# A selective state-space layer on 8 cores: two PSUM banks for u*B, linear pieces in the loop, and all of the quantisation in the head

## The chip, the cores and the metric

One Trainium2 chip, 8 cores, each with one half of one of four sequences. The time is that of the slowest core, in device microseconds. The engines are TensorE (PE, with its weight loads as PEld), VectorE (DVE), ScalarE (ACT), GpSimd (POOL) and SyncE (SP).

## What is computed

For x of (4, 1024, 256), float32, with xn = layernorm(x):

```
xc    = silu(causal depthwise conv of 4 taps over xn + conv_b)
delta = softplus(xc Wd^T + bd);  B = xc Wb^T;  C = xc Wc^T        (16 states)
h_n(t) = exp(A_n delta(t)) h_n(t-1) + delta(t) xc(t) B_n(t);   y = sum_n h_n C_n
gate  = sigmoid(xn Wg^T + bg)
w     = clip(round(kernel / s), -8, 7) * s,   s = max|kernel| / 7
out   = x + (y * gate) Wo^T + bo + xn w + bias + (xn a) b
```

## The kernel before

A core has 512 tokens of its own (MAIN, T = 512) and the 512 before them (PREFIX, in reverse order, zeros in the first half of a sequence). Channels lie on the partitions in two halves h of 128; tokens come in four tiles of 128. The prefix is not scanned: its final state is the sum over its tokens of exp, u and B (`start_state`, L619), which gives the value at which the scan of the own tokens begins. Every engine has its own instruction list written out by hand, with semaphores between them, so the order of the lines is the order on the engine.

Head: TensorE warms up with bf16 products (`keep_busy`, WARM_UPS), makes the low-rank product ab (`ab_ps`), transposes xn, makes the convolution of half 0 (`convolve`, L758), the projections for delta, B and C, and turns u = delta * xc to tokens. VectorE makes the convolution of half 1 (`convolve_prefix`, `convolve_main`), sums of the prefix's delta (`prefix_steps`), u (`main_u`), and the quantisation of the 256x256 kernel, whose first steps (`q_hi`, `q_val`, `q_lo`) are GpSimd's: `quantise_residual` (L675) ahead of `prefix_steps`, and `quantise_rest` (L687: round, clip, scale and add ab into `Wff`) after `times_b_first`, ahead of state 0. ScalarE does silu, softplus and exponentials and copies out of PSUM.

State loop, n from 0 to 15. GpSimd: `times_b` (u times B in token layout, or B on a diagonal for two of the tiles), `times_u` (prefix exponentials times u). ScalarE: for state n-1 the products with C (`times_c`, four of L471), every second time one piece of `times_b_last`, and two exponentials for state n+3. VectorE: two `start_state`, two scans. TensorE for each n: b of state n+1 broadcast into bank 0 (`fill_b`), u*B turned to channels (`turn_ub(n, h)`, index i = 2n + h, in a ring of RING = 3 banks 1 to 3; it waits until scan i - RING is done), the scans' results turned to tokens (`turn_states`, banks 4 and 5), and their products with C turned back and added over all states (`sum_states`, banks 6 and 7). Both gate products stand near states 0 and 1 in banks 6 and 7, ahead of the first sum.

The part xn w + (xn a) b (`linear`, L843) is made for token tiles 0 and 1 in states 13 and 14, in bank 0 ahead of `fill_b`; ScalarE copies it out (`linear_sb`), GpSimd adds it to `xb`. For tiles 2 and 3 it is left in banks 3 and 1 near the end, where the output product (`project_out`) is added. TensorE's loop and end before:

```
for n in range(STATE - 1):
    if FIRST_LINEAR <= n: ... linear(n - FIRST_LINEAR, linear_ps); turn_ub(n + 1, 1); fill_b(n + 1)
    else:                 fill_b(n + 1); turn_ub(n + 1, 1)
    ...  sum_states(n - 1, 0 and 1);  turn_states(n, 0 and 1);  turn_ub(n + 2, 0)
linear(2); turn_states(15, 0); sum_states(14, 0); sum_states(14, 1); sum_states(15, 0)
turn_states(15, 1); linear(3); sum_states(15, 1)
```

## Time and profile before

| | us |
|---|---|
| median of 3 runs (112.99 to 113.21) | 113.08 |
| the profiled execution | 113.41 |
| its span, core 0 | 111.9 |
| busy: PE / PEld / DVE / ACT / POOL | 103.5 / 81.1 / 88.5 / 79.4 / 77.0 |
| output products (L947) in the chain of waits | 3.47 |

The span runs from the first to the last instruction of the slowest core. In a timeline a row is a group of instructions that follow one another: its start, its length, engine, line, operation, what it writes and reads, how many, and in brackets the idle time of the engine before it and what ended that. Starts on ScalarE and VectorE can lie before the end of the row before, as operations are pipelined. An f32 product counts as two records.

### The profile page before, as it was taken

What the parts mean: (1) busy time and instruction counts of PE and PEld (TensorE: products, weight loads), DVE (VectorE), ACT (ScalarE), POOL (GpSimd) and SP (SyncE); (2) the same over time, 40 slices, a digit from 0 to 9 for tenths busy, and PEclk for the clock granted to TensorE, in tenths of its full rate; (3) what the DMA queues carried; (4) which work ended last, traced back from release to release, by engine and by line L of the source; (5) the groups of instructions that cost most, each with busy time, mean ns of one, the idle gap of its engine ahead of it and who ended that gap; (6) DMA issues with size and microseconds to landing.
All of it is one profiled execution on the core that took longest, in us unless ns stands there. A gap on an engine that the chain in (4) does not pass through costs nothing.

```text
span 111.9 us, 2520 instructions; the slowest of 8 cores (109.9 to 111.9 us)
## 1 busy us (share of the span) xinstructions
PE 103.5 (93%) x672; PEld 81.1 (73%) x672; DVE 88.5 (79%) x163; ACT 79.4 (71%) x136; POOL 77.0 (69%) x107
## 2 busy tenths in 40 slices
PE   3999997999987999999999999999999999998970
PEld 1334654444586846998999989989999899978750
DVE  0086677797979887899999999999999976796350
ACT  0066545149695999999999999999999992553200
POOL 3009306780809499999999999999999999920000
PEclk9999999999996569999999999999999999999999
DMA  1889400000000000000000000000000000000013
GB/s 50 221 192 322 104 11 3 0 0 0 3 0 9 0 0 0 0 6 0 0 3 6 0 0 0 0 9 0 0 0 9 0 0 0 0 6 0 0 63 125
DMA packets 3756, 3.19 MB, mean 28 GB/s; under 512 B 912, under 2 KB 3600, under 8 KB 3744
## 3 DMA queue, kind: packets, MB, share of 16 engines
q1 hardware_dynamic: 2656, 2.23, 7.0%
q10 hardware_dynamic: 1088, 0.81, 2.7%
q8 instruction: 6, 0.10, 0.3%
q14 instruction: 6, 0.05, 0.1%
HBM read 2.51 MB, written 0.52 MB: 27 GB/s over the span
## 4 chain that ended last, share of the span: by engine, by line
PE 88%; issue 4%; ACT 2%; DVE 1%; POOL 0%; ACTq 0%; DVEq 0%; POOLq 0%
PE banks L876 13%; PE banks L865 12%; PE banks L828 11%; PE banks L885 9%; PE banks L831 8%; PE banks L801 7%; PE banks L767 6%; PE banks L782 6%; PE banks L839 4%; PE banks L947 3%; PE banks L791 2%; PE banks L846 2%; PE banks L854 2%; PE banks L813 1%; PE banks L891 1%
## 5 line engine op out<-in xcount | busy, mean ns | idle before, releaser
L360 POOL TENSOR_TENSOR exps<-exps,u 128x1024 f32<-128x1024 f32 (+1 forms) x18 | 38.7, 2154 | 3.9 <-ACT exps L461 3.9
L648 DVE TENSOR_TENSOR_SCAN hist<-exps,h,banks 128x512 f32<-128x512 f32 (+1 forms) x32 | 38.2, 1233 | 0.5 <-DVE exps L625 0.5
L461 ACT ACTIVATE exps<-steps,a_col 128x1024 f32<-128x1024 f32 x32 | 36.8, 1263 | 0.0
L471 ACT ACTIVATE hc_tok<-banks,bc_tok 128x256 f32<-128x256 f32 x64 | 27.1, 599 | 6.4 <-PE banks L865 6.4
L625 DVE SCALAR_TENSOR_TENSOR exps<-exps,prefix_counts_sb,banks 128x512 f32<-128x512 f32 x32 | 22.6, 740 | 3.8 <-PE banks L801 3.8
L876 PE MATMUL banks<-ident_sb,hc_tok 128*128 128x128 f32 x128 | 18.3, 276 | 1.0 <-ACT hc_tok L471 0.4
L865 PE MATMUL banks<-ident_sb,hist 128*128 128x128 f32 x128 | 17.0, 273 | 0.1
L828 PE MATMUL banks<-b_diag,u_tok 128*128 128x128 f32 x112 | 17.1, 275 | 0.0
L876 PEld LDWEIGHTS banks<-ident_sb,hc_tok 128*128 128x128 f32 x128 | 13.9, 141 | 3.9 <-issue 2.9
L865 PEld LDWEIGHTS banks<-ident_sb,hist 128*128 128x128 f32 x128 | 14.5, 140 | 1.1 <-issue 1.1
L828 PEld LDWEIGHTS banks<-b_diag,u_tok 128*128 128x128 f32 x112 | 14.9, 191 | 0.1
L831 PE MATMUL banks<-ident_sb,ub_tok 128*128 128x128 f32 x72 | 13.8, 289 | 0.0
L375 POOL TENSOR_SCALAR ub_tok<-u_tok,bc_tok 128x256 f32<-128x256 f32 x23 | 11.4, 508 | 0.8 <-ACT u_tok L508 0.8
L885 PE MATMUL banks<-warm 128*128 128x512 bf16 x34 | 10.2, 469 | 1.7 <-POOL warm L308 1.7
L801 PE MATMUL banks<-ident_sb,bp_tok 128*128 128x128 f32 x64 | 10.1, 283 | 0.9 <-ACT bp_tok L505 0.8
L372 POOL TENSOR_SCALAR b_diag<-ident_sb,bc_tok 128x128 f32<-128x128 f32 x28 | 10.4, 391 | 0.0
L831 PEld LDWEIGHTS banks<-ident_sb,ub_tok 128*128 128x128 f32 x72 | 9.8, 152 | 0.8 <-issue 0.8
L885 PEld LDWEIGHTS banks<-warm 128*128 128x128 bf16 x34 | 3.9, 116 | 7.2 <-issue 5.2
L801 PEld LDWEIGHTS banks<-ident_sb,bp_tok 128*128 128x128 f32 x64 | 7.6, 142 | 1.3 <-issue 1.3
L782 PE MATMUL banks<-xc,WdT 128*128 128x512 f32 x16 | 7.3, 597 | 0.7 <-ACT xc L443 0.7
L767 PE MATMUL banks<-xn,taps 128*128 128x512 f32 x16 | 7.4, 597 | 0.2 <-issue 0.2
L551 DVE BATCH_NORM_STATS2 stats<-x_tok 128x6 f32<-128x256 f32 x8 | 2.8, 411 | 5.8 <-DMA x_tok<-x 5.8
(105 smaller groups left out, 117.7 us busy)
## 6 DMA issues: line engine op xcount, KB each, us to landing
x_tok<-x SPq DMA_DIRECT2D x2, 256.0 KB, 6.0
x_tok<-x ACTq DMA_DIRECT2D x2, 256.0 KB, 6.2
kern_sb<-kern ACTq DMA_DIRECT2D x1, 256.0 KB, 8.3
WdT<-wd_t SPq DMA_DIRECT2D x1, 256.0 KB, 8.2
bias_sb<-bias SPq DMA_DIRECT2D x1, 256.0 KB, 8.0
WgT<-wg_t SPq DMA_DIRECT2D x1, 256.0 KB, 7.9
WoT<-wo_t SPq DMA_DIRECT2D x1, 256.0 KB, 8.2
out<-xn_tok SPq DMA_DIRECT2D x1, 256.0 KB, 2.9
```

Source lines behind the costliest of these rows:

```text
L360: nc.gpsimd.tensor_tensor(eu, eu, u[:, PREFIX, halves], ALU.mult).then_inc(eu_ready, halves.stop - halves.start)
L461: nc.scalar.activation(exps[:, n % EXPS, h].rearrange("p c t -> p (c t)"), steps[:, h].rearrange("p c t -> p (c t)"), ACT.Exp, scale=a_col ...
L471: ins = nc.scalar.activation(hc_tok[:, n % 2, tt], hT_ps[:, tt], ACT.Identity, scale=bc_tok[:, tt, STATE + n:STATE + n + 1])
L625: nc.vector.scalar_tensor_tensor(out=eu, in0=eu, scalar=prefix_counts[:], in1=b_ps, op0=ALU.mult, op1=ALU.mult, accum_out=h0[:, n, h:h + 1 ...
L648: nc.vector.tensor_tensor_scan(hist_slot(n)[:, h, tok], decays(n, h)[:, tok], ub_ps(i)[:, tok], start, ALU.mult, ALU.add).then_inc(scanned, 1)
L767: ins = nc.tensor.matmul(conv_ps(c), taps[:, k], conv_tokens(c, h, k), start=(k == 0), stop=(k == TAPS - 1))
L801: ins = nc.tensor.transpose(b_ps[:, tt * P:(tt + 1) * P], bp_tok[:, tt, n:n + 1].broadcast_to([P, P]), ident[:])
L828: nc.tensor.matmul(ub_ps(i)[:, tt * P:(tt + 1) * P], u_tok[:, tt, h * P:(h + 1) * P], b_diag[:, n % TOKS, tt], start=True, stop=True)
L831: ins = nc.tensor.transpose(ub_ps(i)[:, tt * P:(tt + 1) * P], ub_tok_slot(n)[:, tt, h * P:(h + 1) * P], ident[:])
L865: ins = nc.tensor.transpose(hT_ps[:, tt, h * P:(h + 1) * P], hist_slot(n)[:, h, tt * P:(tt + 1) * P], ident[:])
L876: ins = nc.tensor.matmul(y_ps(j)[:, h, t * P:(t + 1) * P], hc_tok[:, n % 2, 2 * j + t, h * P:(h + 1) * P], ident[:], is_transpose=True, st ...
L885: nc.tensor.matmul(banks[:, bank], warm[:, 0:P], warm[:], start=True, stop=True)
```

## The change

- RING 3 to 2: u*B has banks 1 and 2. In the loop `turn_ub(n + 1, 0)` now stands after the sums of state n-1 and before `turn_states(n)`, `turn_ub(n + 1, 1)` after it.
- Bank 3 holds the linear part of token tiles 0 and 1: four products (`linear(tt, h)`), one in each of states 9 to 12, and stays there until `project_out` is added. The copies into `linear_sb` and GpSimd's two additions are gone. Tiles 2 and 3 have banks 0 and 1, and stand after `turn_states(15, 1)` and after `sum_states(15, 0)`.
- Quantisation: clip, round and scale go to GpSimd, three linked operations between the prefix's u and `times_u(0)`. VectorE only adds ab into `Wff`, ahead of `times_b_first`, and waits for `quantised` there.
- The convolution of half 0 of the own tokens is made on TensorE for the first 256 tokens alone; for the other 256, ScalarE makes the last tap and VectorE the other three (`late_acc`), and silu of that half comes in two pieces.
- The copy of B of the prefix (`bp_tok`) goes from ScalarE to VectorE, `project_bp` before `turn_u`; the first half of u_tok is copied before `times_b_first` has read it, and tiles 0 and 1 of that step read the copy. ab is copied later on ScalarE. 27 warm-ups for 32.

```diff
     COLS = TAPS + 3 + STATE
-    WARM_UPS = 32
+    WARM_UPS = 27
     ACT_TILES = [0, 2] + [1 - n % 2 for n in range(2, STATE)]
...
     TOKS = 3
-    RING = 3
+    RING = 2
+    FIRST_LINEAR = 9
     PAIRS = TT // 2
     PT = T // PAIRS
+    LATE = T // 2
...
     OUT_TILES = [2, 1, 1]
-    COPIED = 2
-    FIRST_LINEAR = STATE - 1 - COPIED
     W = HALVES * D
...
         u_tok_ps = lambda j: banks[:, 6 + j]
-        out_tile = lambda tt: banks[:, (0, 0, 3, 1)[tt], (tt == 1) * D:((tt == 1) + 1) * D]
-        linear_ps = banks[:, 0, 0:D]
+        out_tile = lambda tt: banks[:, (3, 3, 0, 1)[tt], (tt == 1) * D:((tt == 1) + 1) * D]
         conv_ps = lambda c: banks[:, 4 + c]
...
                                         ALU.mult).then_inc(u_ready[PREFIX], 1)
+            pool.wait_ge(residual_ready, 1)
+            link(nc.gpsimd.tensor_scalar(q_val[:], q_val[:], -QMAX - 1.0, QMAX, ALU.max, ALU.min))
+            link(nc.gpsimd.tensor_scalar(q_val[:], q_val[:], 1.0, ROUND, ALU.mult, ALU.add))
+            nc.gpsimd.tensor_scalar(q_val[:], q_val[:], -ROUND, s_q, ALU.add, ALU.mult).then_inc(quantised, 1)
             for h in range(HALVES):
...
             nc.gpsimd.tensor_tensor(xb[:], x_tok[:, MAIN], bias[:, 0].unsqueeze(1).broadcast_to([P, TT, D]),
-                                    ALU.add).then_inc(xb_link, 1)
-            for tt in range(COPIED):
-                pool.wait_ge(linear_copied, tt + 1)
-                pool.wait_ge(xb_link, 1)
-                nc.gpsimd.tensor_tensor(xb[:, tt], xb[:, tt], linear_sb[:, tt], ALU.add).then_inc(xb_ready, 1)
+                                    ALU.add).then_inc(xb_ready, 1)
...
             normalise(MAIN, range(TT // 2))
+            act.wait_ge(ab_done, 1)
+            nc.scalar.copy(ab_sb[:], ab_ps).then_inc(ab_copied, 1)
             def silu(c, h):
-                if h == 0:
+                if c == MAIN and h == 0:
+                    act.wait_ge(conv_done, 2)
+                    nc.scalar.activation(xc[:, c, 0, 0:T - LATE], conv_ps(c)[:, 0:T - LATE], ACT.Silu,
+                                         bias=col(CONV_B, 0))
+                    act.wait_ge(late_done, 1)
+                    nc.scalar.activation(xc[:, c, 0, T - LATE:T], late_acc[:], ACT.Silu).then_inc(xc_ready, 1)
+                elif h == 0:
                     act.wait_ge(conv_done, c + 1)
...
             last_taps(MAIN)
+            act.wait_ge(xt_ready[1], 1)
+            nc.scalar.activation(late_acc[:], xT_ps(MAIN, 0)[:, T - LATE:T], ACT.Identity, bias=col(CONV_B, 0),
+                                 scale=col(TAP + PAD, 0)).then_inc(late_last_tap, 1)
             silu(MAIN, 1)
...
             state_exps(0, 1)
-            act.wait_ge(bp_done, 1)
-            nc.scalar.copy(bp_tok[:], bp_tok_ps).then_inc(bp_ready, 1)
-            for j in reversed(range(PAIRS)):
-                act.wait_ge(ub_first, 2 * (PAIRS - j))
-                nc.scalar.copy(u_tok[:, 2 * j:2 * j + 2].rearrange("p t d -> p (t d)"), u_tok_ps(j)
-                               ).then_inc(u_tok_ready, 1)
+            act.wait_ge(u_turned, 2)
+            nc.scalar.copy(u_tok[:, 0:2].rearrange("p t d -> p (t d)"), u_tok_ps(0)).then_inc(u_tok_ready, 1)
+            act.wait_ge(ub_first, 2)
+            nc.scalar.copy(u_tok[:, 2:4].rearrange("p t d -> p (t d)"), u_tok_ps(1)).then_inc(u_tok_ready, 1)
             act.wait_ge(u_tok_ready, PAIRS)
...
                 dve.wait_ge(bc_ready, 1)
-                for j in reversed(range(PAIRS)):
-                    dve.wait_ge(u_turned, PAIRS - j)
-                    for t in range(2):
-                        nc.vector.tensor_scalar(ub_tok_slot(0)[:, 2 * j + t], u_tok_ps(j)[:, t * D:(t + 1) * D],
-                                                bc_tok[:, 2 * j + t, 0:1], None, ALU.mult).then_inc(ub_first, 1)
+                dve.wait_ge(u_turned, 1)
+                for tt in (2, 3):
+                    nc.vector.tensor_scalar(ub_tok_slot(0)[:, tt], u_tok_ps(1)[:, (tt - 2) * D:(tt - 1) * D],
+                                            bc_tok[:, tt, 0:1], None, ALU.mult).then_inc(ub_first, 1)
+                dve.wait_ge(u_tok_ready, 1)
+                for tt in (0, 1):
+                    nc.vector.tensor_scalar(ub_tok_slot(0)[:, tt], u_tok[:, tt], bc_tok[:, tt, 0:1], None,
+                                            ALU.mult).then_inc(ub_first, 1)
...
+            dve.wait_ge(late_last_tap, 1)
+            for k in range(PAD):
+                s = PAD - k
+                ins = nc.vector.scalar_tensor_tensor(out=late_acc[:], in0=xT_ps(MAIN, 0)[:, T - LATE - s:T - s],
+                                                     scalar=col(TAP + k, 0), in1=late_acc[:],
+                                                     op0=ALU.mult, op1=ALU.add)
+                if k < PAD - 1:
+                    link(ins)
+                else:
+                    ins.then_inc(late_done, 1)
+
             steps_done = [0]
...
                                                              op0=ALU.mult, op1=ALU.add))
-                quant_link_to(nc.vector.scalar_tensor_tensor(out=q_val[:], in0=q_res[:], scalar=s_inv, in1=q_val[:],
-                                                             op0=ALU.mult, op1=ALU.add))
-
-            def quantise_rest():
-                quant_link_to(nc.vector.tensor_scalar(q_val[:], q_val[:], ROUND, -ROUND, ALU.add, ALU.add))
-                quant_link_to(nc.vector.tensor_scalar(q_val[:], q_val[:], -QMAX - 1.0, QMAX, ALU.max, ALU.min))
-                dve.wait_ge(ab_copied, 1)
-                nc.vector.scalar_tensor_tensor(out=Wff[:].rearrange("p h d -> p (h d)"), in0=q_val[:], scalar=s_q,
-                                               in1=ab_sb[:], op0=ALU.mult, op1=ALU.add).then_inc(wff_ready, 1)
+                nc.vector.scalar_tensor_tensor(out=q_val[:], in0=q_res[:], scalar=s_inv, in1=q_val[:],
+                                               op0=ALU.mult, op1=ALU.add).then_inc(residual_ready, 1)
...
                                     ALU.mult).then_inc(bc_ready, 1)
+            dve.wait_ge(bp_done, 1)
+            nc.vector.tensor_copy(bp_tok[:], bp_tok_ps).then_inc(bp_ready, 1)
+            dve.wait_ge(quantised, 1)
+            dve.wait_ge(ab_copied, 1)
+            nc.vector.tensor_tensor(Wff[:].rearrange("p h d -> p (h d)"), q_val[:], ab_sb[:],
+                                    ALU.add).then_inc(wff_ready, 1)
             times_b_first()
-            quantise_rest()
             dve.wait_ge(rest_loaded, 16 * 2)
...
                     pe.wait_ge(pads_ready, 1)
+                width = T if c == PREFIX else T - LATE
                 for k in range(TAPS):
-                    ins = nc.tensor.matmul(conv_ps(c), taps[:, k], conv_tokens(c, h, k),
+                    ins = nc.tensor.matmul(conv_ps(c)[:, 0:width], taps[:, k], conv_tokens(c, h, k)[:, 0:width],
                                            start=(k == 0), stop=(k == TAPS - 1))
...
-            def linear(tt, into):
-                pe.wait_ge(wff_ready, 1)
-                for h in range(HALVES):
-                    ins = nc.tensor.matmul(into, own_tokens(MAIN, h)[:, tt * P:(tt + 1) * P], Wff[:, h],
-                                           start=(h == 0), stop=(h == HALVES - 1 and tt < COPIED))
-                if tt < COPIED:
-                    ins.then_inc(linear_done, 1)
+            def linear(tt, h):
+                nc.tensor.matmul(out_tile(tt), own_tokens(MAIN, h)[:, tt * P:(tt + 1) * P], Wff[:, h],
+                                 start=(h == 0 and tt != 1), stop=False)
...
             project_bc()
+            project_bp()
             turn_u()
-            project_bp()
             pe.wait_ge(bp_ready, 1)
...
             project_gate(0)
-            turn_ub(1, 0)
             for n in range(STATE - 1):
-                if FIRST_LINEAR <= n:
-                    pe.wait_ge(h0_ready, HALVES * (n + 1))
-                    linear(n - FIRST_LINEAR, linear_ps)
-                    turn_ub(n + 1, 1)
-                    fill_b(n + 1)
-                else:
-                    fill_b(n + 1)
-                    turn_ub(n + 1, 1)
-                if n == 0:
-                    project_gate(1)
+                fill_b(n + 1)
                 if n > 0:
...
                         sum_states(n - 1, j)
+                turn_ub(n + 1, 0)
+                if n == FIRST_LINEAR:
+                    pe.wait_ge(wff_ready, 1)
+                if FIRST_LINEAR <= n < FIRST_LINEAR + 2 * HALVES:
+                    linear((n - FIRST_LINEAR) // HALVES, (n - FIRST_LINEAR) % HALVES)
                 for j in range(PAIRS):
                     turn_states(n, j)
-                if n + 2 < STATE:
-                    turn_ub(n + 2, 0)
-            pe.wait_ge(scanned, HALVES * (STATE - 1))
-            linear(2, out_tile(2))
+                turn_ub(n + 1, 1)
+                if n == 0:
+                    project_gate(1)
             turn_states(STATE - 1, 0)
...
             sum_states(STATE - 2, 1)
+            turn_states(STATE - 1, 1)
+            for h in range(HALVES):
+                linear(2, h)
             sum_states(STATE - 1, 0)
-            turn_states(STATE - 1, 1)
-            linear(3, out_tile(3))
+            for h in range(HALVES):
+                linear(3, h)
             pe.wait_ge(wo_loaded, 16)
```

## Rows read from the trace of the kernel before

**Rows 1.** The view of the cores: span and mean granted TensorE clock.

```profile
core 0: 111.9 us, clock 0.969
...
core 6: 110.2 us, clock 1.000
```

**Rows 2.** Timeline of ScalarE: start, length, operation, count [idle before], states 5 to 13.

```profile
64.58 1.69 ACT L471 ACTIVATE hc_tok<-banks,bc_tok 128x256 f32<-128x256 f32 x4
...
68.08 1.71 ACT L471 ACTIVATE hc_tok<-banks,bc_tok 128x256 f32<-128x256 f32 x4
...
71.99 1.74 ACT L471 ACTIVATE hc_tok<-banks,bc_tok 128x256 f32<-128x256 f32 x4
...
90.33 1.86 ACT L471 ACTIVATE hc_tok<-banks,bc_tok 128x256 f32<-128x256 f32 x4
...
94.62 1.57 ACT L471 ACTIVATE hc_tok<-banks,bc_tok 128x256 f32<-128x256 f32 x4 [2.17 <-PE banks L865]
```

**Rows 3.** The chain of waits in order of time: start, length, what.

```profile
38.73 2.96 PE banks L839 x4
...
77.14 0.90 PE banks L876 x8
78.03 0.87 PE banks L865 x8
78.91 0.45 PE banks L828 x4
79.35 0.22 PE banks L831 x2
79.57 0.44 PE banks L801 x4
...
90.96 0.86 PE banks L846 x4
...
100.77 0.41 PE banks L865 x2
...
105.03 3.47 PE banks L947 x16
```

**Rows 4.** Busy time by stretch, TensorE: stretch, length, busy, granted clock, DMA share, GB/s.

```profile
34.00:36.00 2.00, 1.23 (x9) 0.57 0.00 0
```

**Rows 5.** Timeline of TensorE, the last eleven warm-ups.

```profile
8.83 2.54 PE L885 MATMUL banks<-warm 128*128 128x512 bf16 x11
```

**Rows 6.** Timeline of VectorE, 24 to 37 us.

```profile
24.11 1.58 DVE L679 SCALAR_TENSOR_TENSOR q_res<-q_hi,sc,q_res 128x512 f32<-128x512 f32 x1
25.86 0.75 DVE L682 SCALAR_TENSOR_TENSOR q_res<-q_lo,sc,q_res 128x512 f32<-128x512 f32 x1 [0.17 <-DVE q_res L679]
...
30.18 1.51 DVE L704 TENSOR_TENSOR u<-steps,xc 128x512 f32<-128x512 f32 x2
...
32.79 1.66 DVE L634 TENSOR_SCALAR ub_tok<-banks,bc_tok 128x256 f32<-128x256 f32 x4 [0.58 <-PE banks L813]
...
35.19 1.30 DVE L689 TENSOR_SCALAR q_val<-q_val 128x512 f32<-128x512 f32 x1
```

**Rows 7.** Timeline of GpSimd, 23 to 36 us.

```profile
23.48 1.66 POOL L354 TENSOR_TENSOR q_lo<-q_val,q_hi 128x512 f32<-128x512 f32 x1 [0.21 <-POOL q_val L351]
27.90 2.49 POOL L381 TENSOR_TENSOR u<-prefix_delta,xc 128x512 f32<-128x512 f32 x2 [2.76 <-ACT prefix_delta L448]
33.52 2.68 POOL L360 TENSOR_TENSOR exps<-exps,u 128x512 f32<-128x512 f32 x2 [3.12 <-ACT exps L461]
```

**Rows 8.** Timeline of ScalarE, ahead of state 0's products.

```profile
36.92 0.91 ACT L480 ACTIVATE ub_tok<-u_tok,bc_tok 128x256 f32<-128x256 f32 x2
...
45.26 1.57 ACT L471 ACTIVATE hc_tok<-banks,bc_tok 128x256 f32<-128x256 f32 x4 [0.21 <-PE banks L865]
```

**Rows 9.** Timeline of all engines at the end.

```profile
101.28 0.84 ACT L471 ACTIVATE hc_tok<-banks,bc_tok 128x256 f32<-128x256 f32 x2 [0.57 <-PE banks L865]
...
102.26 0.63 PE L876 MATMUL banks<-ident_sb,hc_tok 128*128 128x128 f32 x4 [0.21 <-ACT hc_tok L471]
```

22 lines of the change are left out of this document (8 added, 14 removed).

## The prediction

> **What bounds the kernel now.** First the spans of the cores [rows 1]: the slowest cores are those whose TensorE clock fell; core 0 is followed here (span 111.9 us; its run took 113.41 us, 1.5 more than the span; the median of the runs shown is 113.08). Then ScalarE's timeline in the state loop [rows 2]. Call S(n) the start of the four multiplications by C of state n (`times_c`, L471). S(5) = 64.58, S(6) = 68.08, S(7) = 71.99: steps of 3.50 and 3.91, in turn (3.91 where a `times_b_last` is made too), without an idle mark until 90.33. So ScalarE paces states 0 to 12. At S(13) it has waited 2.17 us. Third the chain of waits [rows 3]: TensorE is in it all along, but its work of one state is 0.90 (sum) + 0.87 (turn states) + 2 x 0.67 (turn u*B) + 0.44 (fill b) = 3.55, less than ScalarE's mean 3.70; it is close behind. The 2.17 comes from a linear piece in front of state 14: 0.86 on TensorE, a wait until ScalarE has copied it out of bank 0, and only then b is filled, for which VectorE stands. Two such states stretch the end: from S(12) = 90.33 to the last sum, 105.03, are 14.70 us. Last the clock [rows 4]: half rate from about 34.3 (0.57 as a mean of 34 to 36), so the first gate product took 2.96 [rows 3] and not 2 x 0.86.
>
> **Head: what arrives earlier.** Five warm-ups less at 2.54/11 = 0.23 [rows 5] save 1.1 us at most on TensorE; `ab` and the transposes follow at once, so all up to `convolve_main` comes about 1.06 earlier (xn_tok is ready before). The main convolution of half 0 loses half its columns, 1.7 us of TensorE. That work goes to VectorE: three 256-column operations; a linked 512-column one takes 0.75 [rows 6] and some 0.1 for its link, of which 0.27 are the other 256 columns, so 0.57 each, the last 0.4: 1.5 us. `quantise_residual` then starts at 23.27 - 1.06 + 1.54 = 23.75. The 1.58 us of L679 [rows 6] was a wait: it ended 0.55 after GpSimd's q_lo (25.14, [rows 7]), where L682 takes 0.75; now q_lo ends at 24.1 and the four steps take 4 x 0.85, to 27.0. The softplus of the prefix comes at about 26.4, so VectorE is late now, by 0.6: `prefix_steps` 27.15 to 29.4.
>
> **Head: where it is lost.** L689 [rows 6] tells the same as L679: 1.30 us, ending 0.3 after GpSimd's `times_u` pair (36.20) [rows 7]. All of these read only SBUF on VectorE. I take it that such an operation and a GpSimd operation exclude each other, and who waits gets the next turn (the pair L360 took 2.68 against 2.49 of L381 [rows 7]). Then, in the new order:
> - GpSimd's prefix u waits for L684 and runs 27.0 to 29.45 (2.49). Its three new steps of quantisation take about 0.65 each with 0.2 between (bounds: 0 where hidden wholly, as its 3.1 us of idle before 33.52 [rows 7] would allow, to 2.3).
> - They alternate with VectorE's two products for u (1.51 for the pair [rows 6]): VectorE 29.45 to 30.15 and 30.8 to 31.5, GpSimd 30.15 to 30.8, 31.5 to 32.15, 32.3 to 33.0.
> - GpSimd goes on with `times_u(0, 0)` at 33.05, since the exponentials, 2.1 earlier than today with the projections that they wait for, are ready by 31.4. VectorE, waiting for `quantised` at 33.1, finds it running: the addition into Wff (0.75, a two-input operation like L682) comes at 34.25 to 34.95. Queued behind it are `times_b_first` and start_state(0).
> - Two pieces of `times_b_first` at 0.415 (1.66/4 [rows 6]) end at 35.8; only then may ScalarE copy the second half of u_tok, done at 36.5, and begin `times_b_last(1)` at 36.64, against 36.92 [rows 8].
>
> So a head that is 1.06 to 2.2 us earlier on TensorE and ScalarE hands ScalarE's chain only **0.28**. The 0.21 that S(0) waited [rows 8] may go as well: S(0) = 44.7 to 44.8. For S(1) TensorE counts: from the start of turn_states(0) to hist turned for state 1 are 0.87 + 0.44 (u*B, state 1, second half) + 1.72 (gate) + 0.44 + 0.90 + 0.67 + 0.44 + 0.29 = 5.8 us. TensorE has had nothing from 33.2 to 36.8 and then runs at half rate as before for some time: u*B of state 0 1.8, gate 3.0 to 3.4, fill 0.4 to 0.9, one u*B: turn_states(0) at 43.0 to 43.7. S(1) = 49.1 (ScalarE's own step) to 49.5; before, 64.58 - 2 x (3.50 + 3.91) = 49.76, a step of 4.5 with the second gate in it. I take **-0.4**.
>
> **Loop: two banks.** Before, the sum of state n-1 stood behind turn_ub(n+1, 1) and directly ahead of turn_states(n). Now turn_ub(n+1, 0) stands between them. The ring that this closes is S(n), last product, sum, turn_ub, turn_states(n+1, 0), S(n+1). Two multiplications take 0.84 and TensorE starts 0.14 after them [rows 9]; two more are 0.72: 1.70; where ScalarE came without a pause they end 0.16 later (1.71 [rows 2] against 1.57 after a wait [rows 8]). Then 0.45 + 0.67 + 0.44 + 0.29 = 1.84 (0.29 is TensorE's end to ScalarE's start: two turned tiles from 100.77, 0.22, and 101.28 [rows 3, 9]). Ring: 3.54 after a pause, 3.70 without one. The step of 3.91 covers it, that of 3.50 doesn't: 0.19 in every second state, S(1) to S(8): **+0.8**. Bounds: 0, and 0.5 a state if VectorE's half rows come late too. fill_b has more slack than before, VectorE's own 3.7 us a state stays.
>
> **Loop: linear pieces.** In states 9 to 12 one f32 product with 256 columns, 0.43, stands in the same ring: 3.97 a state, 15.9 for four, against 90.33 - S(8), or 2 x (3.50 + 3.91) = 14.8: **+1.1**. Bounds: 0.2 (if only its excess over TensorE's idle time counts once) and 1.7.
>
> **End.** Gone are the two linear pieces of 0.86, their copies on ScalarE and the waits for bank 0; states 13 to 15 run at VectorE's 3.7. From S(12), by the steps above: last u*B of state 13 at +1.1, scans of state 13 done +2.3, of state 14 +6.1; of state 15 the first halves +8.9 (turn_ub(15, 1) at +8.2), the last +10.3. turn_states(15, 1) ends at +10.65, but linear(2) 0.86, sum 0.45, linear(3) 0.86, sum 0.45 now follow it: +13.3, where both linear pieces lay before in VectorE's and ScalarE's time. 14.70 becomes 13.3: **-1.4**. The output products and stores are as before.
>
> **Sum.** -0.4 + 0.8 + 1.1 - 1.4 = +0.1 on 111.9; the GpSimd additions of linear_sb that go lie beside other work, 0. On a run of 113.41 that is 113.5, on the median 113.2; the rounding down of each wait speaks for the other direction, as cores that lost most to the clock set today's time and a part of that (core 6 is 1.7 faster [rows 1]) may come back. I take **113.0 us**.
>
> A page bears on the lock that I read from L679 and L689. The Trainium skill, "SBUF — State Buffer", section "Who interferes with whom", says that a VectorE instruction with two SBUF inputs contends with a GpSimd one that reads SBUF, and that the one that issued first holds the pair for its whole length. The trace agrees with 1.58 against 0.75 us; without that rule the sum would be that of rival 1.
>
> **Rivals.**
> 1. The quantisation really hides. If GpSimd's three steps fit before VectorE's products, or Wff is written before `times_u(0, 0)` starts, ScalarE's chain comes 1.3 to 1.6 earlier. For it: GpSimd's 3.1 us idle [rows 7]. Against it: the prefix u is itself held back by L684. 113.0 - 1.4 = 111.6. Chance 0.27.
> 2. The ring of two banks doesn't bind, because sums start from an earlier piece or ScalarE's products end sooner: the +0.8 and half of the +1.1 go: 111.8. Chance 0.10.
> 3. Slower: TensorE's half rate lasts beyond turn_states(0). After 3.6 us without work it is entered in full, and the second gate then costs 3.4 and not 1.7, with sum and turns doubled. It decides from turn_states(0) later than 43.35 (49.15 - 5.8): from there each microsecond goes to S(1) and to the end. +1 to +2.5, I price it 1.4: 114.4. For it: [rows 4]; against it: in the trace the clock returned during the first gate product or soon after. Chance 0.2.
> 4. The new warm-up count leaves the clock down in the first stage: some us on the convolutions. TensorE has work without a gap from the warm-ups on, so this is within rival 3's chance.
>
> **How the numbers follow.** Forecast 113.0 (112.5 to 113.6) 0.43, rival 1 0.27, rival 2 0.10, rivals 3 and 4 0.20. 0.2% is 0.23 us, about what a measurement can tell from no change. Faster: 0.37 + 0.43 x 0.25 = 0.47. Same: 0.19. Slower: 0.20 + 0.43 x 0.32 = 0.34. Range 111.3 to 114.4: it takes in rivals 1 and 2 and half of rival 3.
>
> **What would show it.** Right: Wff's addition starting at the end of the first `times_u` and about 1 us after `quantised`; `times_b_last(1)` at 36 to 37; idle marks on L471 at every second state, at each of states 9 to 12, steps of 3.97 there; no long stall of VectorE at 14; from S(12) to the last sum 13.3. Wrong: `times_b_last(1)` before 36; steps of 3.50 kept; or S(1) later than 50.

## The result

The changed kernel took 113.80 us (median; 113.35 to 114.43), the kernel before 113.12 beside it on the same chips: ratio 1.0056, interval 1.0035 to 1.0077. It is 0.56% slower; 113.0 was forecast, 0.8 too low. One execution was profiled: 113.59 us, with the cores below. Medians of before differ between the groups of runs below, since each group had its own chip and its own runs of before; so ratios, here and below, are the numbers to compare. They leave out executions in the chip's slower state, which makes them rest on 8 of 12 runs for the pair from PSUM, 4 of 6 for the three banks and 2 of 7 for the first better version, while the medians are those of all runs.

The cores of the changed kernel, span and mean granted clock (before: [rows 1]):

```profile
core 2: 111.5 us, clock 0.954
...
core 4: 112.0 us, clock 0.954
core 5: 112.0 us, clock 0.985
core 6: 110.3 us, clock 0.969
```

So the profiled span grew by 0.1 only, as summed. Over all ten runs the slowest of the eight spans had a median of 112.3 (before, in the larger groups of its runs below: 111.7 to 111.9). The profiled execution was a mild one; that is the first thing to see. The clock is the second: before, three of eight cores kept it at 1.000, now every core falls somewhere between 30 and 42 us.

Timeline of ScalarE, core 5 (start, length, operation, count, idle before), against [rows 2, 8, 9]:

```profile
36.09 0.59 ACT L516 COPY u_tok<-banks 128x512 f32<-128x512 f32 x1 [2.80 <-DVE ub_tok L637]
36.82 0.91 ACT L486 ACTIVATE ub_tok<-u_tok,bc_tok 128x256 f32<-128x256 f32 x2
...
44.84 1.54 ACT L477 ACTIVATE hc_tok<-banks,bc_tok 128x256 f32<-128x256 f32 x4
...
49.32 1.58 ACT L477 ACTIVATE hc_tok<-banks,bc_tok 128x256 f32<-128x256 f32 x4
...
52.87 1.57 ACT L477 ACTIVATE hc_tok<-banks,bc_tok 128x256 f32<-128x256 f32 x4
...
56.80 1.58 ACT L477 ACTIVATE hc_tok<-banks,bc_tok 128x256 f32<-128x256 f32 x4
...
75.42 1.57 ACT L477 ACTIVATE hc_tok<-banks,bc_tok 128x256 f32<-128x256 f32 x4
...
79.40 1.57 ACT L477 ACTIVATE hc_tok<-banks,bc_tok 128x256 f32<-128x256 f32 x4
...
83.37 1.57 ACT L477 ACTIVATE hc_tok<-banks,bc_tok 128x256 f32<-128x256 f32 x4 [0.33 <-PE banks L876]
...
91.37 1.58 ACT L477 ACTIVATE hc_tok<-banks,bc_tok 128x256 f32<-128x256 f32 x4 [0.37 <-PE banks L876]
...
100.98 0.84 ACT L477 ACTIVATE hc_tok<-banks,bc_tok 128x256 f32<-128x256 f32 x2 [0.94 <-PE banks L876]
```

The first two rows are the second copy of u_tok and `times_b_last(1)`. The others are S(0), S(1), S(2), S(3), S(8), S(9), S(10), S(12) and the first half of state 15, where S(n) is the start of the four products with C of state n. The steps are 3.55 and 3.93 in states 1 to 7 where they were 3.50 and 3.91, and 3.97 on average where a linear piece is made: 75.42 to 91.37 are 15.95 for four. `hc_tok` of 4 tiles ends in 1.57 instead of 1.7; I read from it that ScalarE has short pauses now, which the view doesn't mark in most states. The chain of waits runs through TensorE in every state, a linear product standing in it:

```profile
80.84 0.90 PE banks L887 x8
81.74 0.45 PE banks L843 x4
82.41 0.43 PE banks L859 x2
82.84 0.87 PE banks L876 x8
```

The head, core 5: VectorE, then GpSimd:

```profile
23.69 0.74 DVE L695 SCALAR_TENSOR_TENSOR q_res<-q_hi,sc,kern_sb 128x512 f32<-128x512 f32 x1
...
29.23 1.77 DVE L715 TENSOR_TENSOR u<-steps,xc 128x512 f32<-128x512 f32 x2
...
33.61 1.60 DVE L731 TENSOR_TENSOR Wff<-q_val,ab_sb 128x512 f32<-128x512 f32 x1 [1.59 <-POOL q_val L386]
35.13 0.86 DVE L637 TENSOR_SCALAR ub_tok<-banks,bc_tok 128x256 f32<-128x256 f32 x2
```

```profile
29.51 2.26 POOL L384 TENSOR_SCALAR q_val<-q_val 128x512 f32<-128x512 f32 x1
31.94 0.62 POOL L385 TENSOR_SCALAR q_val<-q_val 128x512 f32<-128x512 f32 x1 [0.16 <-POOL q_val L384]
32.74 0.69 POOL L386 TENSOR_SCALAR q_val<-q_val,sc 128x512 f32<-128x512 f32 x1 [0.18 <-POOL q_val L385]
33.40 2.93 POOL L360 TENSOR_TENSOR exps<-exps,u 128x512 f32<-128x512 f32 x2
```

The addition into Wff (L731) waited 1.59 us for GpSimd's last step and then took 1.60 instead of 0.75, because `times_u(0, 0)` had begun 0.2 before it. Two products of `times_b_first` (L637) stand behind it, and ScalarE's second copy of u_tok waited 2.80 us for them. Behind that TensorE has nothing to do for 3.85 us, and its clock is at half for the first gate product; the end of VectorE's work follows in the third fence.

```profile
36.89 1.36 PE L846 MATMUL banks<-ident_sb,ub_tok 128*128 128x128 f32 x8 [3.85 <-DVE ub_tok L641]
38.04 3.33 PE L854 MATMUL banks<-xn,WgT 128*128 128x512 f32 x4
...
43.38 1.88 PE L854 MATMUL banks<-xn,WgT 128*128 128x512 f32 x4
```

```profile
99.58 0.75 DVE L655 TENSOR_TENSOR_SCAN hist<-exps,h,banks 128x256 f32<-128x256 f32 x1 [0.16 <-PE banks L846]
100.63 1.39 DVE L655 TENSOR_TENSOR_SCAN hist<-exps,hist,banks 128x256 f32<-128x256 f32 x2 [0.31 <-DVE hist L655]
```

### The profile page after: what moved, and what is told of

Same layout as the page of the kernel before. It is cut to its first block, busy times and chain, and to the rows that moved or that the text cites. A ratio compares the mean times of both kernels' runs of the same rounds, so it can differ in the third digit from the quotient of the medians.

```text
span 112.0 us, 2505 instructions; the slowest of 8 cores (110.3 to 112.0 us)
## 1 busy us (share of the span) xinstructions
PE 99.3 (89%) x667; PEld 79.1 (71%) x667; DVE 88.9 (79%) x165; ACT 79.5 (71%) x135; POOL 78.9 (70%) x108
## 3 DMA queue, kind: packets, MB, share of 16 engines
HBM read 2.51 MB, written 0.52 MB: 27 GB/s over the span
## 4 chain that ended last, share of the span: by engine, by line
PE 65%; DVE 9%; ACT 8%; issue 8%; POOL 5%; DVEq 0%; ACTq 0%; POOLq 0%
PE banks L887 13%; PE banks L843 11%; PE banks L876 11%; PE banks L896 8%; PE banks L846 5%; PE banks L816 5%; ACT exps L467 4%; PE banks L784 3%; PE banks L955 3%; PE banks L859 3%; POOL q_val L384 2%; DVE conv_acc L611 2%; DVE hist L655 1%; POOL exps L360 1%; POOL u L381 1%
## 5 line engine op out<-in xcount | busy, mean ns | idle before, releaser
L655 DVE TENSOR_TENSOR_SCAN hist<-exps,h,banks 128x512 f32<-128x512 f32 (+1 forms) x32 | 39.3, 1241 | 3.2 <-PE banks L846 2.8
L467 ACT ACTIVATE exps<-steps,a_col 128x1024 f32<-128x1024 f32 x32 | 35.3, 1164 | 0.0
L477 ACT ACTIVATE hc_tok<-banks,bc_tok 128x256 f32<-128x256 f32 x64 | 25.3, 482 | 6.4 <-PE banks L876 6.4
L846 PE MATMUL banks<-ident_sb,ub_tok 128*128 128x128 f32 x72 | 13.2, 278 | 3.8 <-DVE ub_tok L641 3.8
L846 PEld LDWEIGHTS banks<-ident_sb,ub_tok 128*128 128x128 f32 x72 | 9.0, 143 | 4.1 <-issue 4.1
L375 POOL TENSOR_SCALAR ub_tok<-u_tok,bc_tok 128x256 f32<-128x256 f32 x23 | 10.9, 482 | 0.6 <-ACT u_tok L516 0.6
L896 PE MATMUL banks<-warm 128*128 128x512 bf16 x29 | 9.1, 480 | 1.7 <-POOL warm L308 1.7
L816 PE MATMUL banks<-ident_sb,bp_tok 128*128 128x128 f32 x64 | 9.6, 273 | 0.0
L896 PEld LDWEIGHTS banks<-warm 128*128 128x128 bf16 x29 | 3.3, 117 | 6.6 <-issue 5.1
L799 PEld LDWEIGHTS banks<-xc,WdT 128*128 128x128 f32 x16 | 2.9, 189 | 4.9 <-issue 4.9
```

The lines of the kernel that those rows point to most:

```text
L375: ins = nc.gpsimd.tensor_scalar(ub_tok_slot(n)[:, tt], u_tok[:, tt], bc_tok[:, tt, n:n + 1], 0.0, ALU.mult, ALU.add)
L467: nc.scalar.activation(exps[:, n % EXPS, h].rearrange("p c t -> p (c t)"), steps[:, h].rearrange("p c t -> p (c t)"), ACT.Exp, scale=a_col ...
L477: ins = nc.scalar.activation(hc_tok[:, n % 2, tt], hT_ps[:, tt], ACT.Identity, scale=bc_tok[:, tt, STATE + n:STATE + n + 1])
L655: nc.vector.tensor_tensor_scan(hist_slot(n)[:, h, tok], decays(n, h)[:, tok], ub_ps(i)[:, tok], start, ALU.mult, ALU.add).then_inc(scanned, 1)
L816: ins = nc.tensor.transpose(b_ps[:, tt * P:(tt + 1) * P], bp_tok[:, tt, n:n + 1].broadcast_to([P, P]), ident[:])
L846: ins = nc.tensor.transpose(ub_ps(i)[:, tt * P:(tt + 1) * P], ub_tok_slot(n)[:, tt, h * P:(h + 1) * P], ident[:])
```

## The experiments

The names before and after are the two kernels. "Now" is the changed kernel. Spans are given where they tell more than the time. A "late core" is one whose TensorE is done with its warm-ups before its x is ready.

**Clock kept up.** Filler products between the projections and behind `fill_b(0)`.

```
             project_bc()
+            pe.wait_ge(prefix_delta_ready, 1)
+            keep_busy(0, 3)
             project_bp()
+            keep_busy(0, 2)
             turn_u()
...
             fill_b(0)
+            pe.wait_ge(delta_ready, HALVES)
+            keep_busy(3, 16)
```

> The changed kernel with bf16 products on TensorE that nobody reads in its empty stretch: 3 after project_bc, 2 after project_bp, 16 after fill_b(0). Theory A (what the forecast missed is the clock: in the changed kernel TensorE goes to half rate on all 8 cores somewhere between 30 and 42 us, earlier or later from core to core, so that the slowest of eight is worse than the one that was profiled): granted clock 1.000 from 28 us on on nearly all cores, the cores' spans within 1 us of each other, slowest about 111, time 112.4 to 112.9, ratio to before below 1. Theory B (the excess is in the loop and the same in every core): spans and time as in the changed kernel, 113.5 to 113.9. Theory C (the second gate ran slow): as A, and S(1) - S(0) falls from 4.48 to 4.46 at most.

113.47 us, ratio 1.0024 (1.0002 to 1.0046). Seven cores had clock 0.998 to 1.000, and still nothing much is won: over all runs the mean of the core spans is 111.28, the same as now. In the traces S(0) comes 8.02 to 8.04 us after `times_b_last(1)` in all sixteen cores of the two kernels, with the clock at half there or not. So in this kernel the half rate around 38 us costs nothing at S(0), which ScalarE's own work paces. The slowest core is of another kind: its x landed late for its TensorE. Core 2, timeline and stretch of TensorE:

```profile
9.44 1.13 PE L902 MATMUL banks<-low_sb 16*128 16x256 f32 x4
11.68 1.45 PE L770 MATMUL banks<-ident_sb,xn_tok 128*128 128x128 f32 x8 [1.11 <-DVE xn_tok L568]
...
13.77 2.80 PE L784 MATMUL banks<-xn,taps 128*128 128x512 f32 x4
```

```profile
12.00:16.00 4.00, 4.00 (x13) 0.57 0.41 137
```

With 27 warm-ups the engine was out of work for 1.1 us ahead of the transposes, the clock was 0.57 from 12 to 16, the convolution took 2.80 instead of 1.96, and the span is 112.8 where the others have 109.2 to 111.6. From the transposes to `times_b_last(1)` this core needs 26.86 us (11.68 to 38.54), core 5 beside it 25.61 (11.09 to 36.70): 0.6 of its delay is the wait, 1.25 come after it, with the clock at half. In the ten runs of now, five had at least one core with a mean clock of 0.970 and a span of 112.0 to 112.9 (7 of 80 core executions); these runs have a mean of 114.10, the other five 113.53. I read them as the same case by clock and span; none of them was traced, and as the runs are sorted by the very spans that make them long, the difference between the two halves is an upper bound of what such a core costs.

**Wff later.** The wait and the addition moved behind the scans of state 3.

```
-            dve.wait_ge(quantised, 1)
-            dve.wait_ge(ab_copied, 1)
-            nc.vector.tensor_tensor(Wff[:]..., q_val[:], ab_sb[:], ALU.add).then_inc(wff_ready, 1)
             times_b_first()
...
                         scan(n, h, j, parts)
+                if n == 3:
+                    (the same three lines)
```

> The changed kernel with VectorE's addition into Wff (and its wait for GpSimd's quantisation) moved from ahead of times_b_first to behind the scans of state 3. Theory (the head's gain is lost in this wait and in the lock behind it: VectorE idle 1.6 us, then 0.9 us held by the first times_u): times_b_last(1) on ScalarE at 34.3 to 34.9 instead of 36.8, S(0) and S(1) 1.5 to 2.3 earlier, the addition costs 0.75 or less in the loop, time 111.5 to 112.4. Rival (ScalarE's and GpSimd's own work sets the loop's start): times_b_last(1) earlier but S(1) by less than 0.5, time 113.3 or more.

113.40, ratio 1.0011 (0.9991 to 1.0031). Forecast were 111.5 to 112.4. In the mean of the traced cores `times_b_last(1)` starts 2.3 us earlier than now, S(0) 1.1 and, with the addition now behind state 3, S(4) 0.6: the next SBUF-only operation is caught in its place. Core 4, VectorE:

```profile
33.30 2.71 DVE L641 TENSOR_SCALAR ub_tok<-u_tok,bc_tok 128x256 f32<-128x256 f32 x2 [0.23 <-ACT u_tok L514]
```

GpSimd, the same core:

```profile
33.31 2.55 POOL L360 TENSOR_TENSOR exps<-exps,u 128x512 f32<-128x512 f32 x2
```

Two operations worth 0.83 needed 2.71, the length of both `times_u`. Taken singly they end at 34.73 and 36.00, each 0.16 behind the end of one `times_u` (34.57 and 35.84): each waited for one, in turn.

**No linear pieces in the loop**, tiles 0 and 1 leaving the output's linear term out (the wait for Wff then stands ahead of tile 2).

```
-                if n == FIRST_LINEAR:
-                    pe.wait_ge(wff_ready, 1)
-                if FIRST_LINEAR <= n < FIRST_LINEAR + 2 * HALVES:
-                    linear((n - FIRST_LINEAR) // HALVES, (n - FIRST_LINEAR) % HALVES)
```

> The changed kernel without the linear pieces of token tiles 0 and 1 (that part of the output, xn w and the low-rank part for these tokens, is left out). Theory (four products of 0.43 us stand in the ring of states 9 to 12, steps 3.97): steps of 3.55 and 3.93 also there, 0.9 to 1.1 us less, time 112.7 to 112.9. Rival (TensorE has room there and ScalarE paces all the same): under 0.4 less.

112.79, ratio 0.9951 (0.9929 to 0.9972); states 9 to 12 take 3.55 and 3.93 again. Against now that is 1.0 us by the medians and 1.2 by the ratios for the four products, as forecast (1.1).

**Three banks, no linear pieces.** The last one with the ring and the order of the kernel before.

```
-    RING = 2
+    RING = 3
...
+            turn_ub(1, 0)
             for n in range(STATE - 1):
                 fill_b(n + 1)
+                turn_ub(n + 1, 1)
+                if n == 0:
+                    project_gate(1)
                 (sums of n - 1)
-                turn_ub(n + 1, 0)
                 (turn_states of n)
-                turn_ub(n + 1, 1)
-                if n == 0:
-                    project_gate(1)
+                if n + 2 < STATE:
+                    turn_ub(n + 2, 0)
```

> As e3_no_linear, but with three banks for u*B and the order of the kernel before (turn_ub(n+1, 1), sums, turn_states, turn_ub(n+2, 0)). Theory of the forecast (the ring through two banks costs 0.19 in each second state): 0.8 to 1.3 us less than e3_no_linear. What the trace after says (steps of 3.55 and 3.93 against 3.50 and 3.91): 0.3 to 0.5 less. Rival (two banks cost nothing, ScalarE only reads from busier banks): no difference.

111.39, ratio 0.9831 (0.9790 to 0.9872): 1.4 less than with two banks, more than the 0.4 that the steps of 3.50 give back between S(1) and S(12). ScalarE in core 5 shows the rest:

```profile
90.05 1.86 ACT L477 ACTIVATE hc_tok<-banks,bc_tok 128x256 f32<-128x256 f32 x4
93.22 1.58 ACT L477 ACTIVATE hc_tok<-banks,bc_tok 128x256 f32<-128x256 f32 x4 [1.31 <-PE banks L876]
96.74 1.57 ACT L477 ACTIVATE hc_tok<-banks,bc_tok 128x256 f32<-128x256 f32 x4 [1.94 <-PE banks L876]
98.59 0.84 ACT L477 ACTIVATE hc_tok<-banks,bc_tok 128x256 f32<-128x256 f32 x2 [0.28 <-PE banks L876]
```

S(12) to S(13) is 3.17 and S(14) to the first half of state 15 is 1.85. With two banks, in core 5 of the run before this one, they are 3.54 and 2.51. So 1.0 us lies in the end. Of the reasons the trace of the changed kernel shows only one, 0.16 us in which VectorE waits for `turn_ub(15, 1)`; that the rest is its half scans coming later is my reading.

**Wff later, and the held pair from PSUM.** To the second experiment:

```
-  nc.vector.tensor_scalar(ub_tok_slot(0)[:, tt], u_tok[:, tt], bc_tok[:, tt, 0:1], None, ALU.mult)
+  nc.vector.tensor_scalar(ub_tok_slot(0)[:, tt], u_tok_ps(0)[:, tt * D:(tt + 1) * D], bc_tok[:, tt, 0:1], None, ALU.mult)
```

> As e2_wff_late, and the last two multiplications of times_b_first read u from PSUM, as the kernel before does, and not ScalarE's copy in SBUF. In e2 that pair took 2.71 us, from 33.30 to the end of both times_u of GpSimd. Theory (a VectorE operation that reads and writes SBUF alone waits for GpSimd's whole operations, and this keeps TensorE from turning u*B): the pair takes 0.85, TensorE starts on u*B about 34.4 instead of 36.2, S(0) and S(1) 0.8 to 1.5 earlier than in e2, time 111.9 to 112.6. Rival (ScalarE's chain or the gates at half clock set S(0)): S(1) within 0.3 of e2, time 113.2 or more.

113.02, ratio 0.9961 (0.9928 to 0.9995); 111.9 to 112.6 were forecast. The pair is free; VectorE, core 1:

```profile
33.35 0.88 DVE L641 TENSOR_SCALAR ub_tok<-banks,bc_tok 128x256 f32<-128x256 f32 x2 [0.23 <-ACT u_tok L514]
...
52.27 2.45 DVE L744 TENSOR_TENSOR Wff<-q_val,ab_sb 128x512 f32<-128x512 f32 x1
```

It takes 0.88 beside a running `times_u`, and S(0) is at 41.3 to 42.0 in the five cores whose clock doesn't fall, where the second experiment had 43.4 in the mean. But the addition into Wff, now in the loop, takes 2.45: it begins 0.55 after a `times_u` of 2.38 and ends 0.6 after it. Everything of state 4 comes later: S(4) is 59.12 - 53.88 = 5.24 after S(3), where now has 3.55, so 1.7 us are gone again (the second experiment lost 0.5 in the same place).

**32 warm-ups in the changed kernel.**

```
-    WARM_UPS = 27
+    WARM_UPS = 32
```

> The changed kernel with 32 warm-ups as before. Theory (with 27, a core whose first x lands late leaves TensorE without work before the transposes, the clock falls at 12 to 16 us, and such a core ends 1 us or more after the others): no core with half clock before 28 us, the slowest core within 0.7 us of the median one, but every core's head up to 1.06 later, S(1) 0.5 to 1.0 later; time 113.5 to 114.3 with less spread than the 113.35 to 114.43 of the changed kernel. Rival (the warm-ups bind nobody, the late cores come from elsewhere): spread and late cores as with 27.

114.80, ratio 1.0141 (1.0115 to 1.0167). That is above the 113.5 to 114.3 forecast. The cores start state 0 about 1.1 us later than now in the mean, and in the traced execution no clock falls before about 32 us. The five runs lie within 0.32 us, where the ten of now spread over 1.08: five warm-ups cost 1.0 us, and no run had a late core.

**The whole convolution on TensorE.**

```
-                width = T if c == PREFIX else T - LATE
+                width = T
```

with the three operations on `late_acc`, its start and its SiLU gone.

> The changed kernel with the main convolution of half 0 wholly on TensorE again (no late_acc). VectorE has 1.5 us less, TensorE 1.7 us more. Theory of the forecast (VectorE bounds the head from convolve_main to Wff): quantise_residual starts 1.5 earlier, but the projections for delta come 1.1 later, so the products for u start 0.3 to 0.9 later or earlier by no more than 0.3; time within 0.5 of the changed kernel. Rival (the late half was what cost): 0.7 or more less.

113.67, ratio 1.0052 (1.0026 to 1.0077): no difference from now that can be measured. As far as these runs can tell, the late half of the convolution buys nothing and costs nothing.

**The linear pieces in eight parts** of 128 columns, one in each of states 5 to 12.

```
+            def linear_part(tt, h, c):
+                nc.tensor.matmul(out_tile(tt)[:, c * P:(c + 1) * P], own_tokens(MAIN, h)[:, tt * P:(tt + 1) * P],
+                                 Wff[:, h, c * P:(c + 1) * P], start=(h == 0 and tt == 0 and c == 0), stop=False)
```

> The changed kernel with the linear pieces of tiles 0 and 1 cut into eight products of 128 columns (0.21 us), one in each of states 5 to 12. Theory (the pieces cost where TensorE's work of a state, 3.55 + 0.43 = 3.98, exceeds ScalarE's mean 3.74): 3.55 + 0.22 = 3.77 a state, so S(12) - S(4) rises by 0.2 to 0.5 instead of 1.1, time 0.6 to 0.9 less than the changed kernel. Rival (the piece costs for standing ahead of turn_states, in the ring): steps of 3.77 at least in each state, and 3.93 where times_b_last is made, so 0.9 or more remain.

113.60, ratio 1.0040 (1.0012 to 1.0069): 0.2 less than now by the medians, which the intervals don't tell from nothing. Steps of 3.77 and 3.92 in states 5 to 12. The state that has `times_b_last` hides its 0.22, the other pays it whole, as the ring is closed already there.

**The kernel before with 27 warm-ups**, nothing else.

> The kernel before with 27 warm-up products in place of 32, nothing else changed. By the theory that fewer warm-ups leave a core whose x lands late without work ahead of the transposes, so that its clock falls between 12 and 16 us: most cores start state 0 as much as 1 us earlier than before (profiled slowest span about 111.3), but in some executions one core has a mean clock some 0.015 under its class and a span about 1 us over it, so the median over the runs gains little or nothing: 112.7 to 113.3, and the runs spread by 1 us and more. By the rival that the five warm-ups are 1.06 us of the head and nothing else: every core 1 us earlier, 112.1, with runs as close together as before. By the rival that the head waits for work of VectorE or GpSimd anyway: 113.1 and no core with a fall at 12 to 16 us.

111.87 (111.64 to 112.17), ratio 0.9880 (0.9850 to 0.9910). The mean of all core spans is 109.80, against 110.66 in the runs of before on the same chip: 0.9 less, and the slowest core gains more, 110.4 against 111.8. None of 48 core executions has the clock and span of the late core, though two of the traced cores waited 0.29 and 0.59 us for xn_tok (their clock stayed at 1.00 from 12 to 16 us). So my expectation that the late core would eat the gain was wrong here. One number of the change, alone, is worth 1.4 us, and the rest of it costs 2.0.

**Head only.** The head of now in front of the loop, ring, linear pieces and end of the kernel before.

> The kernel before with the head of the changed kernel alone (27 warm-ups, the late half of the convolution on VectorE, the quantisation's three steps on GpSimd, the Wff addition ahead of the products with B): ring of three banks, the order of TensorE's loop, the four linear tiles and the end are those of before. By my reading of the profiles the head costs nothing in an ordinary core (S(1) at 49.3 against 49.5) and has the late-x core in some executions: 112.9 to 113.5, with S(1) to S(12) in 40.6 us as before. By the rival that the head is the loss of the whole change and ring and linear pieces are neutral: 113.8 as the changed kernel. By the rival that the loop alone is the loss and the head a gain: 112.5 or less.

113.27, ratio 1.0016 (0.9979 to 1.0052). The slowest span has a median of 111.7 (111.8 in the runs of before beside it); the mean of all is 110.79, 1.0 more than with the 27 warm-ups alone. So what else is done in the head costs 1.0 us in the mean core and 1.4 in the run, and only 2 of the 12 runs had a late core. Its times show where: `times_b_last(1)` starts at 35.0 to 36.9 in cores without a late x, where with 27 warm-ups alone it starts at 34.8 to 36.0. In one core x was late by enough for the fall at 12 us, this time in core 1, the longest (112.7). It isn't the core with the latest x: VectorE's first operation on x starts at 6.35 there and at 6.47 in core 5, but core 1 had done its warm-ups and ab at 10.41 already, core 5 at 11.48:

```profile
11.91 1.94 PE L783 MATMUL banks<-ident_sb,xn_tok 128*128 128x128 f32 x8 [1.50 <-ACT xn_tok L429]
```

**A version from these findings.** Three banks and the old order; nothing linear in the loop; the addition into Wff on GpSimd behind its last `times_u`; the pair from PSUM; all four linear tiles behind the last `start_state`:

```
+            pe.wait_ge(h0_ready, HALVES * STATE)
+            pe.wait_ge(wff_ready, 1)
+            (linear 0)
             turn_states(STATE - 1, 0)
+            (linear 1)
             sum_states(STATE - 2, 0)
             sum_states(STATE - 2, 1)
             turn_states(STATE - 1, 1)
             sum_states(STATE - 1, 0)
+            (linear 2)
             sum_states(STATE - 1, 1)
+            (linear 3)
```

> The changed kernel with a ring of three banks and the order of before, no linear piece in the loop: all four tiles are made behind the last start_state, tiles 0 and 1 in bank 0, tile 2 in bank 3, tile 3 in bank 1. The Wff addition is made by GpSimd behind its last times_u, and the last pair of products with B reads PSUM. Against the run with three banks and no linear tiles 0 and 1 (111.4): two more tiles are 2.06 us of TensorE, of which the 0.75 us ahead of turn_states(15,0) and part of VectorE's waits hide some, so +1.0 to +1.3; S(0) starts about 2 us earlier than there (41.7 to 42.5 in place of 43.7 to 45.6), and nothing is put into the loop, so -1.5 to -2.0: 110.4 to 111.2. By the rival that what is won ahead of state 0 is given back inside the loop whatever stands there: 112.0 or more. By the rival that the late-x core sets the run: 111.5 with a spread of 1 us.

110.88, ratio 0.9721 (0.9633 to 0.9808). S(0) is at 40.8 to 41.9 in six cores, whose clock never fell, and their spans are 105.4 to 106.2. Nothing is given back in the loop: the addition takes 1.28 on GpSimd at 90.35, beside nothing that waits for it. But in five of seven runs one core has 109.1 or more, 109.3 in the traced one. TensorE, core 2:

```profile
24.74 3.67 PE L799 MATMUL banks<-xc,WdT 128*128 128x512 f32 x8 [0.79 <-ACT xc L447]
28.25 1.87 PE L865 MATMUL banks<-WbcT,xc 128*128 128x32 f32 x16
29.95 2.51 PE L808 MATMUL banks<-WbcT,xc 128*128 128x16 f32 x16
32.31 1.95 PE L828 MATMUL banks<-ident_sb,u 128*128 128x128 f32 x8
34.05 1.06 PE L816 MATMUL banks<-ident_sb,bp_tok 128*128 128x128 f32 x4
```

The transposes of u take 1.95, in core 1 they take 1.07: the clock fell at about 31 us (0.78 from 30 to 32, 0.50 from 32 to 40), while the engine was at work without a pause, on narrow products. The narrow products alone don't make it fall: the same ones ran in the six quick cores with the clock at 1.00, and what sets core 2 apart stays open. Here the fall is dear. S(0) comes 9.45 us after `times_b_last(1)` (35.57 to 45.02) where the six have 8.02 to 8.03, and `times_b_last(1)` itself is late.

**The same with fillers** around `project_bp`, three and two, as in the first experiment.

> The last kernel with three short bf16 filler products (128 columns by 512) behind project_bc and two behind project_bp, into bank 0, which is free there. In the run without them every execution but one had a core whose clock fell at about 31 us although TensorE was at work without a pause on the narrow products of project_bc, and whose span was 109 to 110 where the others had 106. By the theory that the narrow products let the clock fall there and the fillers hold it: no core falls between 30 and 40 us, every core has 106 to 107.5 (the fillers lie in TensorE's queue, 5 x 0.22 = 1.1 us in full, and hidden where turn_u waits for u anyway), the run 108.0 to 109.0. By the rival that the fall comes from a core that is late from the start (its x landed late): still one core at 109 and more, the others 1.1 later, run 111 to 112.

109.98 (109.48 to 110.33), ratio 0.9741 (0.9712 to 0.9770). By the ratios that can't be told from the version without fillers (0.9721, from two runs); the medians of all runs are 2.4 us under before there and 2.9 here. What did change is the slow core: the slowest spans are 107.8 to 108.7 where they were 107.6 to 110.0. No core of the traced execution fell at 30 us, and of 40 core executions none has a mean clock under 0.984. What is left is a core of 0.984 in three of five runs, with 108.3 to 108.7; in the traced one its clock was 0.65 from 12 to 16 us: the late x again, which the expectation (108.0 to 109.0) left out. It is a part of the excess only, as the two runs without such a core took 109.48 and 109.97.

**Fillers ahead of the transposes**, in the changed kernel and in the last version.

```
             (ab)
+            keep_busy(7, 3)
             pe.wait_ge(ident_loaded, 16)
             transposes(PREFIX)
```

> The changed kernel with three more bf16 products between ab and the transposes of the prefix. In the trace cores that wait for x there are idle 0.34 to 1.11 us, and the clock of the latest of them is 0.57 from 12 to 16. By the theory that this idle time makes the late core: no core with a mean clock of 0.970 and a span over 112.2, the slowest span of a run 112.0 in every run (now 112.0 and 112.4 to 112.9, half each), the median 113.5 to 113.7; cores that don't wait for x get up to 0.65 later, but hide it, as VectorE's Wff addition decides there. By the rival that the three products are just added to the head: every core 0.65 later, 114.4, as with 32 warm-ups (114.8). By the rival that the late core is late for its x alone and the clock costs nothing: spans over 112.4 stay in half of the runs, 113.8.

> The fastest version so far with the same three products between ab and the transposes. There three of five runs had one core of 108.5 to 108.7 with clock 0.984, and its trace has 0.65 as granted clock from 12 to 16 us. By the theory of the early idle time: no such core, slowest span 107.8 to 108.3, run 109.4 to 109.8, clock 1.000 in all cores. By the rival that the head here has no slack left, since neither Wff nor the pair held back covers it: every core 0.3 to 0.65 later, run 110.2 to 110.5.

114.26, ratio 1.0078 (1.0048 to 1.0107), and 110.47, ratio 0.9745 (0.9714 to 0.9775). In the changed kernel no core with clock 0.970 was left, and the slowest spans lie closer (112.5 to 112.9), but at the place of the late ones, for all cores are later: the mean of the core spans, without one run of 122.9 us, is 112.11 against 111.28. My claim that VectorE's addition would hide the fillers fell: in the traced execution of now seven of eight cores go from the warm-ups and ab to the transposes without waiting for x, and what is put in there delays them for good. So taking the late core away has not made any version faster. In the better version the mean rises likewise, from 107.35 to 108.08, the ratio doesn't move, and a core with 0.984 is still there in four of six runs; against the expectation, then, and whether those are late cores wasn't traced.

## Why the prediction was wrong

- **Head: what arrives earlier.** Right. Five warm-ups were to bring the head 1.06 forward; in the kernel before, 27 of them alone shorten the mean core by 0.9 and the run by 1.4. `quantise_residual` is at 23.69 against 23.75.
- **"xn_tok is ready before", and "TensorE has work without a gap from the warm-ups on".** Wrong. I read it from one core of one execution. In the profiled execution of the changed kernel core 6 waited 0.34 us there (clock 1.00 all the same); with the clock kept up core 2 waited 1.11 and in the head-only run core 1 waited 1.50, and in these two the clock fell at 12 us. Rival 4 was set aside with this sentence. By clock and span it came true in half of the runs, as one core that ends up to 1 us after the rest. By the runs with and without such a core it is worth 0.27 of the median at most (113.80 against 113.53), so it isn't the main part of the miss; with 2 late cores in 12 runs the head alone won nothing either.
- **Head: where it is lost.** This is the step that failed, with the term -0.4 that came from it. The mechanism was right, its sizes were too small. VectorE's operations that read and write SBUF alone and GpSimd's held each other up in the rows shown; that they take turns held for L641 but not for L384, whose 2.26 us end 0.78 behind both VectorE products. `quantised` came at 33.43 instead of 33.0, Wff was done at 35.21 instead of 34.95, `times_b_last(1)` started at 36.82 instead of 36.64. From the first transposes to it the traces give, before in core 0 and now in core 5:

```profile
12.36 1.09 PE L754 MATMUL banks<-ident_sb,xn_tok 128*128 128x128 f32 x8
```

```profile
11.20 1.10 PE L770 MATMUL banks<-ident_sb,xn_tok 128*128 128x128 f32 x8
```

That is 36.92 - 12.36 = 24.56 before and 36.82 - 11.20 = 25.62 now, so 1.06 are lost where 0.78 were forecast (1.06 less the 0.28 left over). And core 0 was a slow one: the cores of before that kept their clock need 24.2, so against them 1.4 are lost, more than the warm-ups bring. S(1) = 49.32 is inside my 49.1 to 49.5, and 0.44 ahead of before's core 0 (49.76). But -0.4 for one core against another isn't -0.4 for the kernel: the mean of S(1) over the eight traced cores is 49.0 in both, and the head-only runs have ratio 1.0016 and a slowest span of 111.7, against 111.8 before. The term -0.4 measured 0.0.
- **Loop: two banks.** The ring is there, its size was less: steps of 3.55 (my ring "after a pause" was 3.54), not 3.70, since ScalarE's four products take 1.57 in each of these states. +0.35 over S(1) to S(8), not +0.8. But two banks cost more than this term: the run with three gives back 1.4, 0.4 up to S(12) and 1.0 behind it.
- **Loop: linear pieces.** Right: 15.95 for four states against 15.9; 1.0 to 1.2 us by the run without them.
- **End.** 91.37 to 105.18, the end of the last sum, are 13.81, not 13.3. I had missed a link of VectorE between the half scans (0.31) and that `turn_ub(15, 1)` comes late with two banks. -0.9, not -1.4: of the 1.0 that the run with three banks gave back here nothing stood in my sum.
- **Sum.** Loop and end: +0.5 forecast (0.8 + 1.1 - 1.4), and +0.5 measured (113.80 against 113.27 of the head alone; 0.35 + 1.1 - 0.9 by the trace). That the total is right is luck: two errors of 0.5 met. Head: -0.4 forecast, 0.0 measured. The rest is the 0.2 that I took off 113.2 because cores with half rate "may come back": they didn't. That is 0.6 of the 0.8; the remaining 0.2 is within the ratio's interval of 0.24 us to either side, and the late core may be in it.
- Rival 1 (the quantisation hides) and rival 2 (no ring) didn't happen. Rival 3 didn't either: the second gate took 1.88.

A page bears on the step of the lock. The Trainium skill, "SBUF — State Buffer", section "Who interferes with whom", says that a VectorE instruction with at most one SBUF input, outside the performance modes that use two ports, doesn't contend with GpSimd, and that `tensor_scalar` can enter such a mode. The trace agrees for the form from PSUM: L641 took 0.88 beside a `times_u`. From SBUF, also with one input tile, it took 2.71, which fits the rule only if it ran in such a mode; no run here shows the mode. The same section says that the one that issues first has the pair for the instruction; 2.45 for L744, begun 0.55 after a `times_u`, agrees.

What stays open: how often a core's x is late. By clock and span it happened in 7 of 80 core executions of now, in 2 of 96 with the whole convolution, in 2 of 96 of the head alone, in 4 of 96 with the linear pieces in eight parts, in 1 of 104 with Wff later and in none of 48 of before with 27 warm-ups; these kernels wait for x alike, but the runs were not all on one chip. Nor were the parts of the head taken apart one by one: the second experiment moved the addition into Wff alone (S(0) 1.1 earlier), and what the three steps on GpSimd and the copy of bp_tok cost by themselves was not tried.

## What to carry to other kernels

Cut a bundle into its parts before believing its sum: here one constant gained 1.4 us, and all the rest of the edit lost 2.0. An idle gap that the profiled core doesn't have may be in another core in every second execution, and the run ends with that one: for a change that shortens a filler, look at what each of the cores waits for behind it. Moving an operation in time, where it and another engine's hold each other up, only moved the wait here (1.60 in the head, 2.45 in the loop); what helped was to take the contact away, by an operand in PSUM (0.88 for 2.71) or by giving the operation to the other engine at a point where nobody waits (1.28, unnoticed).
